# Squares of the first layer of the quantised stage written to the low part of gelu

### What is the reference?

```python
h = x
for blk in range(3):
    i0, i1 = (2 * blk, 2 * blk + 1)
    y = _qlora_linear(h, qweights[i0], scales[i0], biases[i0], lora_a[i0], lora_b[i0])
    y = _layernorm(y, ln_gamma[blk], ln_beta[blk])
    y = jax.nn.gelu(y, approximate=False)
    y = _qlora_linear(y, qweights[i1], scales[i1], biases[i1], lora_a[i1], lora_b[i1])
    h = y + h
return h
```

### Which lines change?

The squares and their sum go to `sq[m]`, an F32 tensor at the place of `g_lo[m]`. The wait for the store of the rows before (`x_out`) moves from ScalarE's first square of a step to VectorE's first normalised value of it. The centred biases are computed behind ScalarE's first four copies of h instead of before them, with `y[1]` for scratch instead of `y[0]`, and VectorE waits for them only at its first normalised value.

```diff
--- before.py
+++ after.py
@@ -1239,6 +1239,7 @@
         y = per_stream("y", [P, RT, dim])
         g_at = at[0]
         g_hi, g_lo = zip(*[(sb(f"g_hi{m}", [P, KT, R], F32R), sb(f"g_lo{m}", [P, KT, R], F32R)) for m in range(STREAMS)])
+        sq = [placed(nc, f"quant_sq{m}", [P, KT, R], F32, g_at + (2 * m + 1) * size_of([P, KT, R])) for m in range(STREAMS)]
         stats = per_stream("stats", [P, RT, 6])
         mv = per_stream("mv", [P, RT, 2])
         var = per_stream("var", [P, RT])
@@ -1444,28 +1445,30 @@
 
         @block.scalar
         def _(act):
-            for b in range(BLOCKS):
-                nc.scalar.activation(y[0][:, b, :], b_all[:, b, :], ACT.Copy, scale=-1.0 / dim, accum_out=b_mean[:, b:b + 1]).then_inc(b_done, 1)
-            act.wait_ge(b_done, BLOCKS)
-            for b in range(BLOCKS):
-                nc.scalar.activation(b_mid[:, b, :], b_col[:, 2 * b, :], ACT.Identity, bias=b_mean[:, b:b + 1]).then_inc(b_done, 1)
-            act.wait_ge(b_done, 2 * BLOCKS)
-            nc.scalar.activation(b_root[:, :, :], b_mid[:, :, :], ACT.Copy, scale=ROOT).then_inc(b_done, 1)
-            act.wait_ge(b_done, 2 * BLOCKS + 1)
+            def centred_biases():
+
+                for b in range(BLOCKS):
+                    nc.scalar.activation(y[1][:, b, :], b_all[:, b, :], ACT.Copy, scale=-1.0 / dim, accum_out=b_mean[:, b:b + 1]).then_inc(b_done, 1)
+                act.wait_ge(b_done, BLOCKS)
+                for b in range(BLOCKS):
+                    nc.scalar.activation(b_mid[:, b, :], b_col[:, 2 * b, :], ACT.Identity, bias=b_mean[:, b:b + 1]).then_inc(b_done, 1)
+                act.wait_ge(b_done, 2 * BLOCKS)
+                nc.scalar.activation(b_root[:, :, :], b_mid[:, :, :], ACT.Copy, scale=ROOT).then_inc(b_done, 1)
+                act.wait_ge(b_done, 2 * BLOCKS + 1)
 
             def enter(t, m, b, k):
 
                 s = S[m]
                 act.wait_ge(s["xT_ps"], KT * t + k + 1)
                 nc.scalar.activation(h_hi[m][:, k, :], tr[k][:, :], ACT.Copy).then_inc(s["h_hi_done"], 1)
+                if isinstance(t, int) and (t, m, k) == (0, 0, KT - 1):
+                    centred_biases()
 
             def square(t, m, b, j):
 
                 s = S[m]
                 act.wait_ge(s["lin_ps"], KT * (BLOCKS * t + b) + j + 1)
-                if b == 0 and j == 0:
-                    wait(act, s["x_out"], 16 * t)
-                nc.scalar.activation(y[m][:, j, :], tr[j][:, :], ACT.Square, bias=b_root[:, b, j:j + 1], scale=ROOT).then_inc(s["sq_done"], 1)
+                nc.scalar.activation(sq[m][:, j, :], tr[j][:, :], ACT.Square, bias=b_root[:, b, j:j + 1], scale=ROOT).then_inc(s["sq_done"], 1)
 
             def spread(t, m, b, _):
 
@@ -1504,7 +1507,6 @@
         @block.vector
         def _(dve):
             dve.wait_ge(filled, 1)
-            dve.wait_ge(b_done, 2 * BLOCKS)
 
             def split_h(t, m, at, k, src):
                 s = S[m]
@@ -1522,7 +1524,7 @@
                 u = BLOCKS * t + b
                 dve.wait_ge(s["sq_done"], KT * u + j + 1)
                 wait(dve, s["part_done"], 2 * u + j - 1)
-                nc.vector.tensor_tensor(y[m][:, 0, :], y[m][:, 0, :], y[m][:, j, :], ALU.add).then_inc(s["part_done"], 1)
+                nc.vector.tensor_tensor(sq[m][:, 0, :], sq[m][:, 0, :], sq[m][:, j, :], ALU.add).then_inc(s["part_done"], 1)
 
             def total(t, m, b, _):
 
@@ -1530,7 +1532,7 @@
                 u = BLOCKS * t + b
                 dve.wait_ge(s["sq_done"], KT * u + KT)
                 dve.wait_ge(s["part_done"], 2 * u + 2)
-                nc.vector.scalar_tensor_tensor(y[m][:, 0, :], y[m][:, KT - 1, :], LN_EPS / P, y[m][:, 0, :], ALU.add, ALU.add).then_inc(s["sum_done"], 1)
+                nc.vector.scalar_tensor_tensor(sq[m][:, 0, :], sq[m][:, KT - 1, :], LN_EPS / P, sq[m][:, 0, :], ALU.add, ALU.add).then_inc(s["sum_done"], 1)
 
             def spread(t, m, b, _):
 
@@ -1543,6 +1545,10 @@
                 s = S[m]
                 if j == 0:
                     dve.wait_ge(s["row_done"], BLOCKS * t + b + 1)
+                    if b == 0:
+                        wait(dve, s["x_out"], 16 * t)
+                        if isinstance(t, int) and (t, m) == (0, 0):
+                            dve.wait_ge(b_done, 2 * BLOCKS)
                 nc.vector.scalar_tensor_tensor(y[m][:, j, :], tr[j][:, :], b_mid[:, b, j:j + 1], rstd_row[:, :], ALU.add, ALU.mult).then_inc(s["normed"], 1)
 
             def low(t, m, b, k):
@@ -1638,7 +1644,7 @@
                 s = S[m]
                 pe.wait_ge(s["sum_done"], BLOCKS * t + b + 1)
                 for r in range(RT):
-                    last = nc.tensor.transpose(by_rows[:, r, :], y[m][:, 0, r * P:(r + 1) * P], ident)
+                    last = nc.tensor.transpose(by_rows[:, r, :], sq[m][:, 0, r * P:(r + 1) * P], ident)
                 last.then_inc(s["sum_ps"], 1)
 
             def spread(t, m, b, _):
```

### What does the profiler show before the change?

How to read it: one execution, slowest core, us unless ns; L and a number is a source line. 1 busy time by engine, 2 the same in 40 slices (tenths; PEclk the granted TensorE clock), 3 DMA queues, 4 the chain that set the end, 5 groups by cost and what they waited for, 6 DMA issues and landing times.

```text
span 2344.4 us, 35695 instructions
## 1 busy us (share of the span) xinstructions
PE 2249.4 (96%) x11839; PEld 1876.6 (80%) x11839; DVE 1494.6 (64%) x2746; ACT 1277.6 (54%) x2449; POOL 693.6 (30%) x993
## 2 busy tenths in 40 slices
PE   7999999998699999999999999999999999999997
PEld 6999999997578777778787787877877788888886
DVE  3666666676565665666666567566566766666666
ACT  4455555555545354354463444535445577777775
POOL 2565555665100100101001010010010235555555
PEclk9999999998899999999999999999999999999999
DMA  5122221235101102002011020110210423333322
GB/s 146 55 99 89 98 104 51 103 136 155 59 1 55 54 1 90 18 18 72 18 54 54 18 72 18 54 54 0 89 49 19 160 73 108 107 107 107 107 90 72
DMA packets 101704, 166.12 MB, mean 71 GB/s; under 512 B 19664, under 2 KB 22480, under 8 KB 101520
## 3 DMA queue, kind: packets, MB, share of 16 engines
q1 hardware_dynamic: 97328, 163.69, 20.5%
q10 hardware_dynamic: 4320, 1.71, 0.3%
HBM read 115.05 MB, written 50.33 MB: 71 GB/s over the span
## 4 chain that ended last, share of the span: by engine, by line
PE 52%; DVE 11%; ACT 5%; DMA 3%; issue 2%; POOL 1%; DVEq 0%; POOLq 0%; ACTq 0%
PE quant_bank L2002 6%; PE quant_bank L2004 6%; PE quant_bank L2003 6%; PE quant_bank L1631 5%; PE quant_bank L1632 4%; PE quant_bank L1633 4%; PE quant_bank L1661 3%; PE quant_bank L1662 3%; PE quant_bank L1663 3%; DMA x_d<-quant_y 3%; DVE quant_g_lo L1551 2%; DVE quant_h_lo L1512 2%; PE quant_bank L1682 2%; PE quant_bank L1684 2%; PE quant_bank L1683 2%
## 5 line engine op out<-in xcount | busy, mean ns | idle before, releaser
L1429 POOL TENSOR_TENSOR quant_up_rstd<-quant_up_var,quant_minus_half 128x4 f32<-128x4 f32 x48 | 48.6, 1012 | 916.5 <-DVE quant_up_var L1539 916.5
L1631 PE MATMUL quant_bank<-quant_h_hi,kept_W_hi 128*128 128x512 f32 x768 | 308.0, 401 | 7.1 <-DVE quant_h_lo L1512 7.1
L1632 PE MATMUL quant_bank<-quant_h_hi,kept_W_lo 128*128 128x512 f32 x768 | 304.3, 396 | 0.0
L1633 PE MATMUL quant_bank<-quant_h_lo,kept_W_hi 128*128 128x512 f32 x768 | 304.2, 396 | 0.0
L1468 ACT ACTIVATE quant_y<-quant_bank,quant_b_root 128x512 f32<-128x512 f32 x192 | 127.3, 687 | 296.1 <-DMA x_d<-quant_y 158.3
L1967 DVE TENSOR_TENSOR mlp_g_lo<-quant_bank,mlp_g_hi 128x512 fp32r<-128x512 f32 x256 | 176.4, 689 | 106.8 <-ACT quant_bank L1904 106.7
L1903 ACT ACTIVATE mlp_g_hi<-quant_bank,mlp_b 128x512 fp32r<-128x512 f32 x256 | 177.4, 693 | 71.6 <-PE quant_bank L2004 63.7
L1661 PE MATMUL quant_bank<-quant_g_hi,kept_W_hi 128*128 128x512 f32 x512 | 209.0, 408 | 0.0
L1662 PE MATMUL quant_bank<-quant_g_hi,kept_W_lo 128*128 128x512 f32 x512 | 203.6, 398 | 0.0
L1663 PE MATMUL quant_bank<-quant_g_lo,kept_W_hi 128*128 128x512 f32 x512 | 203.3, 397 | 0.0
L1525 DVE TENSOR_TENSOR quant_y<-quant_y 128x512 f32<-128x512 f32 x96 | 66.5, 693 | 212.5 <-ACT quant_y L1468 211.5
(11 more groups left out here) (309 smaller groups left out, 5846.9 us busy)
## 6 DMA issues: line engine op xcount, KB each, us to landing
delta_x_in<-L_attn_x_d SPq DMA_DIRECT2D x16, 1024.0 KB, 8.2
delta_x_res<-L_attn_x_d SPq DMA_DIRECT2D x16, 1024.0 KB, 5.6
x_d<-delta_z SPq DMA_DIRECT2D x64, 256.0 KB, 2.1
quant_y<-x_d SPq DMA_DIRECT2D x16, 1024.0 KB, 5.1
x_d<-quant_y SPq DMA_DIRECT2D x16, 1024.0 KB, 4.2
mlp_x_in<-x_d SPq DMA_DIRECT2D x16, 1024.0 KB, 10.3
mlp_x_res<-x_d SPq DMA_DIRECT2D x16, 1024.0 KB, 6.6
out_d<-mlp_z SPq DMA_DIRECT2D x15, 1024.0 KB, 8.7
```

The costliest lines, as they stand in the source:

```text
L1631: mm(tr[j][:, :], W_hi[2 * b][:, k, cols], h_hi[m][:, k, :], start=k == 0, stop=False)
L1632: mm(tr[j][:, :], W_lo[2 * b][:, k, cols], h_hi[m][:, k, :], start=False, stop=False)
L1633: last = mm(tr[j][:, :], W_hi[2 * b][:, k, cols], h_lo[m][:, k, :], start=False, stop=k == KT - 1)
```

### How fast was the old version?

| | |
|---|---|
| time, median of 3 | 2350.44 us (2347.72 to 2354.53) |
| profiled execution, own time | 2346.15 us |
| its span | 2344.4 us |
| TensorE busy in the span | 2249.4 us (96%) |
| VectorE, ScalarE, GpSimd busy | 1494.6, 1277.6, 693.6 us |
| TensorE busy from 612 to 1840 us | 1188.25 of 1228.00 us |
| ScalarE, VectorE busy in that stretch | 588.10, 762.87 us |
| store of finished rows, issue to landing | 4.2 us, median of 16 |

### What was predicted before the run?

The prediction took TensorE to bound the quantised stage. Closing 14 gaps at 2.0 us each gave 28 us, with 0.2 us for the biases and no new wait: 2322 us, range 2316 to 2330 us.

### Did it help?

New time over old: 0.9854, so faster.

| | before | changed |
|---|---|---|
| time, median | 2349.08 us (4 runs) | 2315.44 us (2313.07 to 2318.21, 4 runs) |
| ratio, 95% interval | | 0.9854 (0.9832 to 0.9876) |
| profiled execution, own time | 2346.15 us | 2318.21 us |
| its span | 2344.4 us | 2316.4 us |
| TensorE busy | 2249.4 us (96%) | 2245.4 us (97%) |

The kernel is 33.6 us faster, where 28 us were forecast with a range from 2316 us. The same kernel run again gave 2316.32 us in one call and 2315.44 us in another, 33.6 and 34.5 us under the runs of before beside it.

The account below looks back on a forecast made before the run.

Parts of the forecast that it names:

- What bounds the kernel there: Quantised stage, 612 to 1840 us: TensorE is busy 1188 of 1228 us, so only waits opening gaps on it pay.
- no new wait would appear: VectorE's first normalised value, now waiting for the store, starts 8 us after the landing, so its wait ends at once.
- the danger that the forecast named: Stores landing over 8 us later, say 10, hold VectorE's in-order queue: 14 times 2 us, about 2365 us; slower: chance 0.02.
- The biases, forecast at 0.2 us: Stage start: bias operations hold ScalarE from 617.10 to 620.03, but transposes end about 620.6; moving them gains 0.2 us.
- What a gap costs, taken as 2.0 us: TensorE before transposes of the summed squares: one step's gaps cost about 1.6 and 2.0 us; 2.0 each, 14 times, 28 us.

### Why the time fell by 33.6 us and not by 28

**The cause.** The squares of a step waited on ScalarE for the store of the step before, which landed after the products were done. TensorE therefore stood idle before 14 transposes of the sum. With the squares in another buffer those 14 gaps are gone, 33.6 us in all: at least 28 us of idle time and restart, and up to 6 us that TensorE lost at half clock beside some of the gaps. When the wait alone was put back in front of the squares, with the new buffer kept, the kernel took 2351.5 us, 1.0006 of the kernel before. So the gain is this wait and not the buffer.

**What bounds the kernel there: right.** The forecast took TensorE as the bound and counted only gaps on it, not ScalarE's 158.3 us of waiting. TensorE's busy time stayed within 4 us, and the gain is a fifth of those 158.3 us.

**That no new wait would appear: right.** The forecast gave the moved wait 8 us to spare, read in the trace of before, where the landing itself held the work ahead of the normalised values. In the changed kernel they start earlier and the stores keep their place in the step, so it has 7.0 us to spare for stream 0 and 6.2 us for stream 1. VectorE never waits for a store there. When each store was issued after the next step's row had been copied, 11.3 and 13.2 us later in the step, VectorE waited 14 times for 5.4 us each and the kernel took 2377.6 us. So the danger that the forecast named is real, and the normal landing is 6 to 7 us away from it. The forecast named it at about 2365 us for a store that is 10 us later. Its own terms, 14 times 2 us on top of 2322, give 2350 us; for the other 15 us it has no price, and no run was made at 10 us.

**The biases, forecast at 0.2 us: right in being negligible.** Moved alone, they gave 1.0001 of the time of before (0.9991 to 1.0011). The squares alone gave 0.9852, the full gain.

**What a gap costs, taken as 2.0 us: too small. This is the step that failed.** "I take 2.0 for each: 14 x 2.0 = 28 us" counts idle time and a slow restart, and puts the clock at nothing. The measured cost is 33.6 / 14 = 2.4 us. Idle time and restart were sized well: steps of the kernel before that ran at full clock took 151.9 to 152.4 us against 148.2 after, 3.7 to 4.2 us for two gaps. Missing was what an idle TensorE does to its own clock. In the profile of before, three stretches of 3.4 us at half clock, 1.2 GHz where the rest of steps 1 to 7 has 2.4, lie in steps 1 and 2, each beside the end of one of these gaps. Those steps lasted 154.1 and 155.6 us. In four profiles without the gaps there is none in steps 1 to 7.

The decisive run kept the wait and filled the gaps with 105 products of no use. It took 2343.1 us, 0.9972 of the time of before (0.9962 to 0.9982), or 6.8 us less though the squares waited for the stores as long as ever (158.0 us). Steps 1 to 7 ran at full clock, and steps 1 to 6 took 151.9 to 152.6 us each, as the full-clock steps of before. The granted clock of all runs gives the same size. Over 56 runs of the kernel before the mean granted clock was 0.98457 and over 13 of the changed one 0.98677, which is 2 x (1 - 0.98457) x 2349.7 = 72.5 us at half clock against 61.3. At half clock at most half the time is lost, so 11.2 us of it are worth up to 5.6 us, an estimate. The remaining 28.4 or more of the 34.0 us between the means are the idle time and restart that had been forecast. How much a stretch costs differs: step 2 of before, with two of them, took 3.4 us more than the average of steps 3 to 6, but over the 56 runs of the kernel before a run was only some 0.26 us longer for each us more at half clock, anywhere in the kernel.

The Trainium skill, in "TensorE: Matmul & The Clock Gate", Part 1 on the clock gate, says that the gate passes TensorE's clock at two levels, set by how busy the engine has been recently. The rows here agree: the granted clock is 1.00 or 0.50 and falls beside idle stretches. The profile of before held the missing term: its longest gap, of 2.6 us, ended at 811.87 us, and the granted clock is 0.50 from 811.5 to 814.8 us. The forecast looked at the idle time and the restart alone.

**The range.** It ran from 2316 us and missed the median by 0.6 us. Runs of one kernel spread by 5 us and more (2311.5 to 2318.3 us in one call), and slower runs have the lower clock (0.989 in the fastest of these, 0.985 in the slowest). The same kernel again had its median at 2316.3 us, just inside, so which side of the lower end it falls on is chance. That it lies 6 us under the forecast is not: a range whose lower end stands 6 us under the forecast left no room for a term of that size.

**What stays open.** Why only some gaps bring the clock down wasn't settled. Of the 14 gaps in a profile, two to four had a stretch at half clock beside them. These were gaps of 2.0 us and more, taken from the start of the last product to that of the transposes, less a product's 0.23 us. None of the gaps near 1.5 us had one, but many of 2.0 us had none either. With the wait put back for one stream alone, the costs were 16.1 us and 12.1 us. Their sum, 28.1 us, is below the 33.6 us of both together, but the intervals are too wide to call that an effect of gaps following each other. The times of these two kernels alone don't show the clock's share either.

### What carries over to other kernels?

Count a wait by the gap that it opens on the engine that sets the pace, and then look at that engine's clock just behind the gap, because an idle TensorE can cost more than its idle time (here 33.6 us where 28 were counted). When a buffer with several lives makes work wait for a store, move the early, short-lived use to space that is dead at that moment, and put the wait at the last user that needs it; where in the chain it stands decides the loss (33.6 us at the first square, 8.4 us at the first sum, none at the normalised value). If a gap can't be closed, work of no use in it can still pay, here 6.8 us.

### What did the runs show of the hardware?

- Gaps of TensorE of about 2 us can bring stretches at half clock, though most bring none: 12 stretches beside gaps of 2.0 to 3.4 us in five profiles with the wait for the store, and none in steps 1 to 7 of six profiles without those gaps (the changed kernel three times, the squares alone, both filled kernels). Gaps of 0.7 us with one of 2.0 us (wait at the first sum) had none.
- With three gaps of 2.0, 1.7 and 2.6 us close together in every step, every one of steps 1 to 7 had a stretch of 6.8 us at half clock.
- 105 products issued into gaps while TensorE would be idle made the kernel 6.8 us faster, and the same 105 products where nothing was idle made it 24.2 us slower, 0.23 us each.
- Without gaps the steps 1 to 6 are equal to 0.02 us, 148.23 to 148.25 us, in the profiles of the changed kernel, of its repetition and of the squares alone.
